# Two graph layers on one core: half of layer 1's norm on GpSimd, its shift between the value additions, the h pieces in slots 6 to 9

### Which function is being tuned?

```python
def _layernorm(x, axis=-1, eps=1e-5):
    m = jnp.mean(x, axis=axis, keepdims=True)
    v = jnp.var(x, axis=axis, keepdims=True)
    return (x - m) / jnp.sqrt(v + eps)

# layer 0: x is (16, 1024, 256), adj (16, 1024, 1024)
h = jnp.maximum(_layernorm(x, axis=-1), 0.0)
# Q, K, V = projections of h, 8 heads of 32
scores = jnp.einsum('bhnd,bhmd->bhnm', Q, K) * SCALE
scores = jnp.where(adj[:, None] == 0, -jnp.inf, scores)
attn = jnp.nan_to_num(jax.nn.softmax(scores, axis=-1), nan=0.0)
out = jnp.einsum('bhnm,bhmd->bhnd', attn, V)       # heads joined to (b, n, 256)
x = x + jnp.einsum('bno,po->bnp', out, Wo) + bo
# layer 1
h = jnp.maximum(_layernorm(x, axis=-1), 0.0)
e_k = leaky_relu(jnp.einsum('bid,bjd->bij', h * a_k[:, 0], h), 0.2)   # k = 0..3
scores = -9e15 where adj == 0, e_{k-1} where adj == k
x = x + jnp.einsum('bij,bjd->bid', softmax(scores, axis=-1), h)
```

### What was edited?

ScalarE norms only tiles 0 to 3, all in slot 5. GpSimd does tiles 4 to 7, as four scalings with shift and then one maximum with 0 over all four tiles, in its order behind the reciprocal deviation and ahead of the edge masks. The transposes of the third and fourth h pieces wait for that. The shift on VectorE moves from behind both value additions of slot 4 to between them. The h pieces move from slots 8 to 11 into 6 to 9. In the tail GpSimd does its half of the last graph's norm in the same way.

```diff
-NORM = {5: (0, 1, 2, 3), 6: (4, 5), 7: (6, 7)}
+NORM = {5: (0, 1, 2, 3)}
...
         for n in range(4):
-            behind[8 + n].append(("h", n))
+            behind[6 + n].append(("h", n))
...
+        l_scaled, l_hp = sem("l_scaled"), sem("l_hp")
...
+            def layer_norm(o):
+
+                pool.wait_ge(l_nmr, o + 1)
+                settle(pool)
+                for t in range(4, NT):
+                    nc.gpsimd.tensor_scalar(h1[:, t, :], x1[:, t, :], rstd[:, t:t + 1], nmr[:, t:t + 1],
+                                            ALU.mult, ALU.add).then_inc(l_scaled, 1)
+                pool.wait_ge(l_scaled, 4 * (o + 1))
+                settle(pool)
+                nc.gpsimd.tensor_scalar(h1[:, 4:, :], h1[:, 4:, :], 0.0, None, ALU.max).then_inc(l_hp, 1)
+
             def stage(b, later):
                 o, base = b - 1, LOADS * b
                 next_masks(b, NT - 1)
                 layer_rstd(o)
+                layer_norm(o)
...
             layer_rstd(B - 1)
+            layer_norm(B - 1)
...
             out_copy(o, GROUPS - 1, 0, False)
-            layer_norm(o, range(NT))
+            layer_norm(o, range(4))
...
                     for kind, n in ahead[s] + behind[s] if s in PROMPT else ():
                         evacuate(kind, n)
+                        if earlier and (kind, n) == ("value", 2):
+                            layer_shift(o)
...
-                    if earlier and s == 4:
-                        layer_shift(o)
...
             def h_transposes(o, n, i):
                 k, c = n % 2, n // 2
-                pe.wait_ge(l_hn, NT * o + 4 * c + 4)
+                if c:
+                    pe.wait_ge(l_hp, o + 1)
+                else:
+                    pe.wait_ge(l_hn, 4 * (o + 1))
```

### What does the profiler show before the change?

The page is one execution under the profiler, slowest core; times in us unless marked ns, Lnnn a source line. Parts: engine busy times, 40 slices in busy tenths (PEclk is TensorE's granted clock), DMA queues, the critical chain, the costliest instruction groups (busy, mean ns, idle before and its releaser), DMA issues. The chain is left out here.

```text
span 3592.0 us, 96785 instructions
## 1 busy us (share of the span) xinstructions
PE 3252.4 (91%) x32304; PEld 2698.2 (75%) x32304; DVE 2823.2 (79%) x5398; ACT 2447.6 (68%) x4548; POOL 1112.3 (31%) x568
## 2 busy tenths in 40 slices
PE   5789989999998999989999998999999899998975
PEld 4567878777787887778777787877778788787854
DVE  4668888787888878888887888878888887888752
ACT  4666776767677677766767677676767767776641
POOL 1142333324233242422324233332423324242222
PEclk8899999999999999999999999999999999999988
DMA  5754646565464755646476464746546475564501
GB/s 132 208 134 143 174 128 195 131 190 158 132 180 123 217 134 163 166 127 181 129 210 157 141 172 123 203 126 191 159 138 179 123 216 134 162 167 122 150 30 41
DMA packets 331134, 546.84 MB, mean 152 GB/s; under 512 B 44481, under 2 KB 209601, under 8 KB 328385
## 3 DMA queue, kind: packets, MB, share of 16 engines
q1 hardware_dynamic: 330432, 538.36, 54.5%
HBM read 286.53 MB, written 134.22 MB: 117 GB/s over the span
## 5 line engine op out<-in xcount | busy, mean ns | idle before, releaser
L879 DVE CUSTOM_DVE_ANT_0 sm<-ps,bias 128x1024 f32<-128x1024 f32 x1024 | 1245.9, 1217 | 75.1 <-issue 31.0
L604 ACT ACTIVATE sm<-sm,mn 128x1024 f32<-128x1024 f32 x1024 | 1179.2, 1152 | 83.5 <-DVE mn L879 82.5
L1229 PE MATMUL pT<-ident,sm 128*128 128x128 f32 x6400 | 856.8, 276 | 83.8 <-ACT pt L615 76.4
L1229 PEld LDWEIGHTS pT<-ident,sm 128*128 128x128 f32 x6400 | 726.5, 141 | 258.4 <-ACT pt L615 123.0
L531 POOL TENSOR_SCALAR gbias<-adj_half 128x512 bf16<-128x512 int32 x256 | 492.7, 1925 | 1338.2 <-DVE mn L1002 971.3
L615 ACT COPY pt<-pT 128x512 f32<-128x512 f32 x784 | 456.1, 582 | 544.4 <-PE pT L1229 530.6
L1217 PE MATMUL ps<-ks,qs 96*128 96x512 f32 x2048 | 747.2, 446 | 81.9 <-DVE mn L879 78.3
L514 POOL TENSOR_SCALAR bias<-adj_half 128x512 bf16<-128x512 int32 x256 | 492.2, 1923 | 681.5 <-DMA adj_half<-in_adj_dram 588.0
L903 DVE COPY pt<-pT 128x512 f32<-128x512 f32 x560 | 384.1, 686 | 206.5 <-PE pT L1229 196.5
L1248 PE MATMUL pG<-pt,v 128*32 128x128 f32 x16128 | 510.8, 278 | 30.0 <-DVE pt L903 19.6
L1248 PEld LDWEIGHTS pG<-pt,v 128*32 128x32 f32 x16128 | 440.6, 111 | 106.3 <-issue 91.1
(11 more groups left out here) (106 smaller groups left out, 3695.8 us busy)
## 6 DMA issues: line engine op xcount, KB each, us to landing
adj_half<-in_adj_dram SPq DMA_DIRECT2D x512, 256.0 KB, 4.1
bounce<-turned SPq DMA_DIRECT2D x896, 128.0 KB, 2.5
pt<-bounce SPq DMA_DIRECT2D x224, 512.0 KB, 4.6
ks<-parts SPq DMA_DIRECT2D x384, 128.0 KB, 2.6
qs<-parts SPq DMA_DIRECT2D x384, 128.0 KB, 2.8
x<-in_x_dram SPq DMA_DIRECT2D x16, 1024.0 KB, 5.7
out_dram<-x SPq DMA_DIRECT2D x128, 128.0 KB, 4.6
wqk<-ks SPq DMA_DIRECT2D x60, 256.0 KB, 7.5
```

What stands on the lines that cost most here:

```text
L604: nc.scalar.activation(sm[:, ring(t), :], sm[:, ring(t), :], ACT.Exp, scale=-1.0, bias=mn[:, t:t + 1], accum_out=den[:, t:t + 1]).then_inc ...
L879: nc.vector.tensor_tensor_reduce(out=sm[:, ring(t), :], in0=ps[t % 2][:, :], in1=bias[:, node, :], scale=1.0, scalar=3e38, op0=ALU.add, op ...
L1229: last = nc.tensor.transpose(pT[c][:, j * P:(j + 1) * P], sm[:, ring(t), m * P:(m + 1) * P], ident[:, :])
```

### How fast was the old version?

| what | before |
|---|---|
| time, median of 3 runs | 3588.59 us (3587.13 to 3589.55) |
| profiled execution, its own time / its span | 3593.83 us / 3592.0 us |
| TensorE (PE) busy | 3252.4 us, 91% |
| VectorE (DVE) busy | 2823.2 us, 79% |
| ScalarE (ACT) busy | 2447.6 us, 68% |
| GpSimd (POOL) busy | 1112.3 us, 31% |
| mean granted TensorE clock | 0.977 of full speed |

### Did it help?

Change in run time: -0.48%.

| what | before | after |
|---|---|---|
| time, median of 6 runs | 3589.07 us (3587.13 to 3593.61) | 3572.64 us (3568.70 to 3579.71) |
| ratio after / before, 95% interval | | 0.9952 (0.9942 to 0.9962) |
| span of the profiled execution | 3592.0 us | 3570.4 us |
| mean granted TensorE clock in it | 0.977 | 0.972 |

The kernel is faster by 0.48%, 16.4 us. On a second chip, where before took 3596.07 us, the same change gave 0.9932 (0.9913 to 0.9950).

The account below looks back on a forecast made before the run. Prediction: no engine full in slots 6 to 12, ScalarE has least slack, VectorE bounds afterwards. 15 x 1.3 = 19.5 us gained gives 3569 us, range 3549 to 3592; faster by over 0.2%: 0.69, within 0.2%: 0.17, slower: 0.14.

Parts of the forecast that it names:

- The norms on ScalarE: Slots 6 to 12: two pairs of norms, about 2.16 us, sit on ScalarE's order ahead of copies TensorE waits for.
- its 18.06: ScalarE's busy us of the 20.69 us in slots 6 to 12, claimed to fall to 15.9.
- Of the 2.16 us I count 1.3 as gained: Slots 4 to 12 of each stage: 1.3 us gained, chosen between none and 3.4 us, for 15 of 16 graphs.
- the h pieces' place: Pieces move from slots 8 to 11 into 6 to 9, costing what they cost before; slots 10 and 11 become plain.
- VectorE was said to bound the stretch afterwards: Slots 6 to 12: VectorE's 17.30 us stays and bounds; it reaches slot 12's turned tile without a backlog.
- The earlier shift: Frees ScalarE's first four norms about 1.3 us sooner; counted as nothing, since slot-5 transposes wait for the last value product.
- GpSimd was estimated at 6 to 8 us: Tiles 4 to 7: about 4 us, plus maximum 2.3 to 3.9; ends before 1138.5, third piece due near 1143.
- The tail: End of the kernel: the change is neutral there within 1 us.

### Why was the prediction nearly right, and where it missed?

The main cause of the gain: ScalarE's time in slots 6 and 7 of a stage. Four norm instructions, 2.17 us, stood there on ScalarE ahead of the PSUM copies that TensorE's transposes wait for. With only these four moved to GpSimd the kernel took 3573.47 us against 3596.07 before (ratio 0.9936). With them moved and the same 2.17 us of instructions put back on ScalarE it took 3586.11 against 3587.05, on another chip (ratio 1.0).

- The norms on ScalarE were taken as the cost of this stretch: right. The split alone shortens each of 15 stages by 1.38 us. So the 2.17 us of instructions gave 64% of their own length. ScalarE's busy time in slots 6 to 9 fell by 1.66 us (9.82 to 8.16) and not by 2.17, since each pair overlaps the instructions next to it: the pair put back at 1129.66 starts inside the 0.20 us of the one at 1129.57. The prediction took the full 2.16 off its 18.06. The other 0.28 us became idle time of ScalarE.
- "Of the 2.16 us I count 1.3 as gained" for all three parts (the split, the h pieces' place and the shift) together: this term was mis-sized. It fits the split alone (1.38). At full clock the whole change shortens a stage by 2.00 us (slots 6 to 15, 30.04 to 28.04). The term was set by a guess between two bounds, 0 and 3.4 us, and it ascribed nothing to the h pieces' place by itself. The place does matter: at full clock it adds 0.62 us to the split's 1.38, and alone it gives 0.44 us (30.04 to 29.60). The total came out near the forecast (16.4 us, and 27.5 on a second chip, against 19.5) because part of these 2.00 us is lost again, which the forecast did not have. That the two misses offset each other is luck.
- The clock was left out of the sum, and it takes back most of what the moved pieces add. Without h pieces slots 10 and 11 leave TensorE busy only 3.36 of 4.74 us (4.49 of 5.99 before). In 7 of 15 stages of the first profile, and in 4 on the second chip, the granted clock then falls to 0.50 in slots 10 to 12, and slots 12 and 13 take 8.0 to 8.7 instead of 7.1 us. It also fell there in 8 of 15 stages with the shift alone put back and in 9 with the h pieces moved and no split, and in none of the 15 stages of before, of the split alone or of the split with ScalarE's load put back. So the falls go with the place of the h pieces. Why they come in some stages and not in others stays open. The mean of slots 6 to 15 over the middle stages is thus 28.56 and 28.44 us, against 28.65 for the split alone. The whole change at 3568.59 and the split alone at 3573.47 can't be told apart (0.9913 to 0.9950 against 0.9921 to 0.9951). With the pieces moved and no split, the kernel took 3595.91 us, the time of before. The Trainium skill, "TensorE: Matmul & The Clock Gate", section "What's actually happening", names two clock states, 1.2 and 2.4 GHz, set by how busy the array has been lately. The windows agree: 0.50 and 1.00 of full speed, and TensorE was less busy in the windows ahead of the two falls that were looked at (1.55 and 1.59 of 2.5 us, and 0.73 of 2.5).
- VectorE was said to bound the stretch afterwards, with its 17.30 us as before, and to be relieved in slots 10 and 11: the busy times bear this out, though no run tests it by a change of VectorE's work. It is busy 18.72 of 19.56 us in slots 6 to 12, and slots 10 and 11 went from 5.99 to 4.74 us. The 17.30 did not stay, as VectorE already reaches work of slot 12 and beyond within this stretch. The page "Perfetto Trace Analysis" of the Trainium skill, section "Optimization Strategy", says that the most-contended engine can change over time within one kernel. This case agrees: over the span TensorE is busiest with 91%, in slots 6 and 7 of before ScalarE with 4.07 of 4.07 us.
- The earlier shift was given no value: right for the slots in which it acts. ScalarE's norms start sooner (0.95 us of wait instead of 2.39), but the slot-5 transposes come 5.21 us after rstd's start in both kernels. With the shift put back, slots 0 to 11 are equal within 0.01 us a stage. That kernel took 3574.22 us against 3568.59, and the intervals of the two overlap (0.9922 to 0.9954, 0.9913 to 0.9950).
- GpSimd was estimated at 6 to 8 us and held harmless: harmless was right, with 7.1 us to spare, and the estimate too high. The four scalings took 2.17 us, not 4, and the maximum 2.78, together 5.14 us. The rate used for the scalings was that of a mask instruction on int32 input (512 elements in 1.92 us), an upper bound for f32 ones (256 in 0.55).
- The tail was called neutral within 1 us. Its span from the shift to the end grew from 130.3 to 132.1 us, and was 132.4 in the second profile of the changed kernel. Up to the first edge mask it fell from 14.92 to 14.35 us, so the norm is not what lengthened it. With the split alone, whose tail has the same instructions, it took 130.6 us. The last 54 us ran at a granted clock of 0.77 instead of 0.84, but also at 0.78 with the split alone. What the lengthening comes from stays open.

The account of the two profiled executions: the start and the first stage lose 4.0 us (by chance, since another execution of the changed kernel gained 3.9 us there), the rest of the tiles gain 27.5, the tail loses 1.8. Within rounding that is the 21.6 us between the spans 3592.0 and 3570.4. Of the 27.5 us, 21.7 stand in slots 6 to 15 of the 15 stages. Another 4.2 us stand in slots 44 to 60, whose work the change leaves alone. The kernel with ScalarE's load put back, no faster than before on its chip, is as short there (741.2 us over 15 stages, 741.3 after the change, 745.4 before), so these 4.2 us are not put down to the change.

### What carries over to other kernels?

Read the limit of a stretch from its own slots, not from the page: ScalarE at 68% of the span was the engine that TensorE, at 91%, waited for here (1.03 us ahead of slot 8's transposes), because small work stood in ScalarE's program order ahead of a PSUM copy that TensorE needs. Taking 2.17 us of such work away was worth 1.38 us a stage, and an engine with 7 us to spare may take 2.4 times as long for it (5.14 us here against 2.17). Moving work out of a stretch in which TensorE has little to do can drop its clock for the next stretch (here in 4 to 9 of 15 stages), so look at the granted clock of the slots behind a gap that you open.

### What did the runs show of the hardware?

- GpSimd's f32 scaling with a scale and a shift per partition takes 554 ns for 128x256, against 592 ns for the norm with relu on ScalarE, and its f32 maximum against a constant takes 2.78 us for 128x1024. Per column that is 2.2 and 2.7 ns, while a mask from int32 to bf16 takes 3.8 (1.92 us for 512). The two-input f32 addition of 2048 columns takes 4.59 us on average; the Trainium skill, "GPSIMD Engine Reference", section "Elementwise — side-by-side cycle accounting", gives 4497 ns for it, and the trace is 2% above that.
- VectorE did not slow down beside GpSimd's added f32 work: the mask instruction that ran at 1129.22 us beside the scalings took 1.21 us, the copy at 1132.46 beside the maximum 0.69 us as elsewhere, and the mask's mean over the kernel was 1217 ns before and 1216 after.
- The same work of the first stage took 195.9 to 203.5 us in three executions, with the granted clock from 0.88 to 0.91 between 65 and 280 us. That is 7.6 us of scatter, about half of what this change is worth.
